# A two-block macaron layer: work moved between engines in the first attention, and reordered around the second attention and the shared expert

## The edit

In the first attention the mask and the second square of the last key block's diagonal go from VectorE to GpSimd, with a semaphore of their own; VectorE keeps the other three blocks. In the shared expert the transposes of a tile's gate are issued before the first half of the tile after next, and the product with `SW2` behind it; the last two tiles (`LATE` is 6) are stored behind the loads of the first four experts. In the second attention the first four projections are followed by the second transposes, four tiles of the values and the fifth projection, and the last three projections lie among the row scores; the fillings of the stack's padding rows are moved ahead, and one load of a stack is issued before a store. Clearing the tails of the rows of `xbuf`, two DMAs in one piece after the sums are loaded, becomes sixteen DMAs in the first eight units. At four places TensorE gets extra transposes of the identity whose results nobody reads (`keep_busy`).

```diff
@@ -327,6 +328,12 @@
+    def store_tiles(n, lo, hi):
+        for t in range(lo, hi):
+            sp.wait_ge(S["s_y"], n * T + t + 1)
+            sp.dma_start(y_dram[n][0][t * P:(t + 1) * P, :], X[:, t, :]).then_inc(S["y_stored"], 16)
@@ -347,16 +354,11 @@
             load(k, k, True)
+        store_tiles(n, LATE, T)
                 load(NB * h + k, k)
-    def store_tiles(n):
-        for t in range(T):
-            sp.wait_ge(S["s_y"], n * T + t + 1)
-            sp.dma_start(y_dram[n][0][t * P:(t + 1) * P, :], X[:, t, :]).then_inc(S["y_stored"], 16)
@@ -395,12 +397,14 @@
     sp.dma_start(WA[:, :, :], d["wa1"]).then_inc(S["attn1_in"], 16)
-    store_tiles(0)
+    store_tiles(0, 0, LATE)
-    for s in range(2):
-        sp.dma_start(slots[:, :, s, D:], bc(empty[:, s, D:], [P, NE, ROW - D], 1)).then_inc(S["init_rows"], 16)
+    def clear_slots(lo, hi):
+        for s in range(2):
+            sp.dma_start(slots[:, lo:hi, s, D:], bc(empty[:, s, D:], [P, hi - lo, ROW - D], 1)).then_inc(S["init_rows"], 16)
@@ -430,6 +434,8 @@
         max_rows(u + 2, (u + 2) % 4)
+        if u < 8:
+            clear_slots(4 * u, 4 * u + 4)
@@ -462,6 +468,12 @@
         last.then_inc(S[f"xt_psum{b}"], 1)
+    def keep_busy(n, bank):
+        for _ in range(n):
+            nc.tensor.transpose(PS[:, bank, 0:P], ident[:, :], ident[:, :])
@@ -571,6 +583,7 @@
         ff_add(1, 0)
+        keep_busy(14, 1)
@@ -639,6 +652,7 @@
                 pe.wait_ge(S["a0_v"], T)
+                keep_busy(14, 4)
@@ -652,7 +666,10 @@
-            pe.wait_ge(S["u0_e"], 4 * u + j + 1)
+            if j == TB - 1:
+                pe.wait_ge(S["u0_last"], u + 1)
+            else:
+                pe.wait_ge(S["u0_e"], 3 * u + j + 1)
@@ -728,7 +745,7 @@
     def shared(n):
-        def second_half(t):
+        def turn_gated(t):
@@ -737,6 +754,9 @@
             last.then_inc(S["s_gt_psum"], 1)
+        def second_half(t):
+            q = n * T + t
@@ -751,9 +771,10 @@
         for t in range(T):
-            second_half(t)
+            turn_gated(t)
                 first_half(n, t + 2)
+            second_half(t)
@@ -814,6 +835,9 @@
         pe.wait_ge(S["s_y"], T * (n + 1))
+        for r in range(2):
+            pe.wait_ge(S[f"g_scatter{r}"], (n + 1) * 4 * TOPK * 16)
+        keep_busy(12, 3)
@@ -825,12 +849,14 @@
     def attn1():
+        pe.wait_ge(S["y_sum"], 1)
+        keep_busy(16, 4)
         pe.wait_ge(S["attn1_in"], 16)
-        for r in range(8):
+        def project(r):
             b, half, x = r // 4, r // 2 % 2, r % 2
-            if r == 4:
-                ln_transposes(4, 1)
@@ -955,17 +981,23 @@
         for r in range(4):
+            project(r)
+        ln_transposes(4, 1)
+        for t in range(TB):
+            project_v(t)
+        project(4)
+        for r in range(4):
             row_scores(z)
-            if 8 <= z < 16 and z % 2:
-                project_v((z - 9) // 2)
-            if z == 19:
+            if z in (3, 7, 11):
+                project(5 + z // 4)
+            elif z == 19:
                 turn_maxima(0)
-            if z >= 20 and z % 2 == 0:
-                project_v(4 + (z - 20) // 2)
+            elif z >= 20 and z % 2 == 0:
+                project_v(TB + (z - 20) // 2)
@@ -1205,10 +1237,10 @@
             v.tensor_tensor(diag, diag, bc(mask[:, :], [P, MU, P], 1), ALU.mult).then_inc(S["u0_masked"], 1)
-            if 0 < j < TB - 1:
+            if j:
                 v.tensor_tensor(far, far, far, ALU.mult)
-            dve.wait_ge(S["u0_masked"], 4 * u + j + 1)
+            dve.wait_ge(S["u0_masked"], 3 * u + j + 1)
@@ -1223,10 +1255,10 @@
         for u in range(8):
-            for j in range(TB):
+            for j in range(TB - 1):
                 powers(u, j)
-                if u and j == (TB - 2 if u == 7 else TB - 1):
-                    rows(u - 1)
+            if u:
+                rows(u - 1)
@@ -1351,8 +1383,11 @@
-        for r in range(8):
+        def rest1(r):
             rest(T + r, r % 2, PS[:, 6 + r % 2:7 + r % 2, :], PT[r // 4][0][:, qk_part(r), :], 1)
+        for r in range(5):
+            rest1(r)
@@ -1458,6 +1493,8 @@
             maximum(z)
+            if z in (6, 10, 16):
+                rest1(5 + (z - 6) // 4)
@@ -1709,29 +1746,22 @@
         last.then_inc(S["stack_pad01"], 1)
-        deviation(4, 0)
-        evacuate_xt(LN_TURN[4], 0)
-        deviation(4, 1)
-        def mid_part(r):
-            split_mid(T + r, r % 2, PT[r // 4][1][:, qk_part(r), :], 1)
-        for r in range(9):
-            if r == 4:
-                evacuate_xt(LN_TURN[4], 1)
-            if r == 2:
-                mid_part(1)
-            if r < 8:
-                act.wait_ge(S["sp_psum"], T + r + 1)
-                split_high(T + r, PT[r // 4][0][:, qk_part(r), :], PS[:, 6 + r % 2:7 + r % 2, :])
-            if r and r != 2:
-                mid_part(r - 1)
+        for k in range(2):
+            act.wait_ge(S[f"y_added{k}"], 16 * NE)
         last.then_inc(S["stack_pad23"], 1)
-        act_fn(lam[:, 4:5], one[:, 0:1], ACT.Exp)
+        deviation(4, 0)
+        evacuate_xt(LN_TURN[4], 0)
+        deviation(4, 1)
+        def high_part(r):
+            act.wait_ge(S["sp_psum"], T + r + 1)
+            split_high(T + r, PT[r // 4][0][:, qk_part(r), :], PS[:, 6 + r % 2:7 + r % 2, :])
+        def mid_part(r):
+            split_mid(T + r, r % 2, PT[r // 4][1][:, qk_part(r), :], 1)
@@ -1792,8 +1822,22 @@
+        high_part(0)
+        high_part(1)
+        mid_part(0)
+        mid_part(1)
+        high_part(2)
+        high_part(3)
+        mid_part(2)
+        evacuate_xt(LN_TURN[4], 1)
+        mid_part(3)
             copy_v(t)
+        for r in range(4, 8):
+            high_part(r)
+            mid_part(r)
+        act_fn(lam[:, 4:5], one[:, 0:1], ACT.Exp)
@@ -1863,8 +1907,13 @@
+            pool.wait_ge(S["u0_square"], 8 * u + 8)
+            last = EJ[TB - 1][:, :, 0:P]
+            ch.link(p.tensor_tensor(last, last, bc(mask[:, :], [P, MU, P], 1), ALU.mult))
+            p.tensor_tensor(last, last, last, ALU.mult).then_inc(S["u0_last"], 1)
     def dispatch(n):
-        pool.wait_ge(S["init_rows"], 64 + 32 * n)
+        pool.wait_ge(S["init_rows"], 64 + 256 * n)
@@ -1901,6 +1950,7 @@
             pool.wait_ge(S[f"y_added{k}"], 16 * NE)
+        ch.link(p.memset(stack_mem[64:96, 4096:8192], 0.0))
@@ -1937,8 +1987,6 @@
-        pool.wait_ge(S["sp_parts"], T + 8)
-        ch.link(p.memset(stack_mem[64:96, 4096:8192], 0.0))
```

More of the change, by code:

```diff
@@ L157, in macaron_kernel @@
         PIECES = 7
+        LATE = 6
         PT = [[W13[:, 1024 * (3 * b + c):1024 * (3 * b + c + 1)].bitcast(BF16).rearrange("p (x t) -> p x t", x=4)
@@ L249, in macaron_kernel @@
         sp_psum sp_high sp_rest sp_mid sp_parts sp_stored00 sp_stored01 sp_stored10 sp_stored11
-        u0_scores u0_square u0_far u0_masked u0_e u0_av u0_os u0_ot u0_rec u0_rows u0_va
+        u0_scores u0_square u0_far u0_masked u0_e u0_last u0_av u0_os u0_ot u0_rec u0_rows u0_va
         att_ready0 att_ready1 wo_psum0 wo_psum1 res_done0 res_done1
@@ L419, in _ @@
             max_rows(0, 0)
+            load_unit(3)
             store_half(1, 1, 0)
-            load_unit(3)
             max_rows(1, 1)
@@ L439, in _ @@
             sp.dma_start(SW13, d["sw13"]).then_inc(S["sw13_in"], 16)
-            store_tiles(1)
+            store_tiles(1, 0, LATE)
             experts(1)
```

## The computation

```python
x = x + 0.5 * ffnA(ln(x))      # dense 256x256 + LoRA of 8 experts, top 2
x = x + attnA(ln(x))           # 16 heads of 16; a = (q.k)**4, causal, a / sum(a); q, k: RoPE, then LayerNorm
x = x + 0.5 * ffnA(ln(x))
x = x + 0.5 * moe(ln(x))
x = x + attnB(ln(x))           # 16 heads; softmax(q1.k1) - lambda * softmax(q2.k2), RMS norm per head
x = x + 0.5 * moe(ln(x))

def moe(x):                    # 32 experts, top 6, capacity 256, inner 176; shared: inner 352
    y = scatter(weights * (silu(xb @ w1) * (xb @ w3)) @ w2)
    return y + silu(x @ sw1) * (x @ sw3) @ sw2
```

## Where the time went without the edit

| what | value |
|---|---|
| time, median of 3 runs | 952.25 us (951.28 to 952.51) |
| the profiled execution: time, span | 956.09 us, 954.2 us |
| busy over the span: TensorE, VectorE, ScalarE, GpSimd | 83%, 55%, 44%, 42% |

### One profiled run, no edit

The page is one execution under the profiler, slowest core; times in us unless marked ns, Lnnn a source line. Parts: engine busy times, 40 slices in busy tenths (PEclk is TensorE's granted clock), DMA queues, the critical chain, the costliest instruction groups (busy, mean ns, idle before and its releaser), DMA issues.

```text
span 954.2 us, 13814 instructions
## 1 busy us (share of the span) xinstructions
PE 787.8 (83%) x4057; PEld 459.3 (48%) x4064; DVE 523.4 (55%) x1372; ACT 417.6 (44%) x851; POOL 405.4 (42%) x494
## 2 busy tenths in 40 slices
PE   6864778767889999965699999988975869999991
PEld 4531235445567777742243323232333647777770
DVE  5896797643123333424388898877754123333341
ACT  3256785421113333352557777766762113333330
POOL 0263000057626767660411222211274715767673
PEclk9985899778989999995799999999996989999996
DMA  8936769623378777749844334211032349777766
GB/s 251 300 105 168 212 141 309 183 82 126 131 208 166 155 157 157 157 72 119 144 99 110 80 92 91 46 24 23 5 110 75 138 138 194 156 163 156 161 116 155
DMA packets 154034, 130.54 MB, mean 137 GB/s; under 512 B 50232, under 2 KB 150136, under 8 KB 153720
## 3 DMA queue, kind: packets, MB, share of 16 engines
q1 hardware_dynamic: 130936, 102.96, 42.7%
q0 software_dynamic: 23040, 26.83, 16.0%
HBM read 78.54 MB, written 55.16 MB: 140 GB/s over the span
## 4 chain that ended last, share of the span: by engine, by line
PE 55%; DMA 11%; DVE 11%; issue 10%; ACT 6%; POOL 4%; SPq 2%; POOLq 0%; ACTq 0%; DVEq 0%
PE PS L785 8%; DMA y1b<-stack_mem,meta_i 6%; PE PS L870 6%; PE PS L886 6%; PE PS L944 6%; PE PS L726 4%; PE PS L789 4%; PE PS L801 3%; PE PS L745 3%; PE PS L804 2%; POOL y1a L1890 2%; PE PS L462 2%; PE PS L767 2%; PE PS L551 2%; DMA parts<-W 2%
## 5 line engine op out<-in xcount | busy, mean ns | idle before, releaser
L1363 DVE TENSOR_REDUCE nm<-PS 128x1 f32<-128x512 f32 x256 | 161.8, 683 | 35.9 <-PE PS L870 35.4
L1788 ACT ACTIVATE e_mem<-PS 128x512 f32<-128x512 f32 x256 | 139.2, 599 | 54.5 <-PE PS L944 53.6
L1310 DVE COPY stack_mem<-PS 128x512 f32<-128x512 f32 x64 | 44.3, 692 | 185.7 <-PE PS L767 185.7
L785 PE MATMUL PS<-stack_mem,W 128*112 128x256 f32 x512 | 139.5, 396 | 3.1 <-DVE stack_mem L1310 3.1
L1874 POOL DMA_INDIRECT xbuf<-W,idx x96 | 94.9, 989 | 93.1 <-issue 83.4
L1682 ACT ACTIVATE stack_mem<-PS,meta_w 128x256 f32<-128x256 f32 x128 | 53.8, 471 | 136.6 <-PE PS L804 136.6
L870 PE MATMUL PS<-stack_mem 96*128 96x512 bf16 x256 | 98.6, 392 | 14.4 <-DMA stack_mem<-parts 7.2
L785 PEld LDWEIGHTS PS<-stack_mem,W 128*112 128x112 f32 x512 | 86.7, 179 | 39.1 <-issue 19.9
L944 PE MATMUL PS<-stack_mem 99*128 99x512 bf16 x256 | 96.6, 383 | 3.0 <-ACT e_mem L1788 2.4
L886 PE MATMUL PS<-e_mem,VA 128*32 128x512 f32 x512 | 68.2, 605 | 0.8 <-ACT e_mem L1788 0.7
L801 PE MATMUL PS<-stack_mem,e_mem 112*128 112x256 f32 x256 | 66.0, 380 | 2.2 <-ACT stack_mem L1682 2.2
(11 more groups left out here) (211 smaller groups left out, 1337.0 us busy)
## 6 DMA issues: line engine op xcount, KB each, us to landing
stack_mem<-xbuf SPq DMA_DIRECT2D x64, 289.0 KB, 3.6
xbuf<-empty SPq DMA_DIRECT2D x2, 4624.0 KB, 27.8
parts<-W SPq DMA_DIRECT2D x64, 128.0 KB
stack_mem<-w_dram SPq DMA_DIRECT2D x128, 64.0 KB
stack_mem<-parts SPq DMA_DIRECT2D x32, 192.0 KB
stack_mem<-parts SPq DMA_DIRECT2D x64, 96.0 KB
stack_mem<-w_dram SPq DMA_DIRECT2D x64, 88.0 KB
W<-w_dram SPq DMA_DIRECT2D x1, 3080.0 KB, 17.3
```

The source lines that it names most:

```text
L785: last = mm(PS[0:IA, 2 + 2 * (k % 2) + x, 0:CAP], weights(e, c, lo, IA), XBT[k % 2][:, c, :], start=(c == 0), stop=(c == C - 1))
L1310: v.tensor_copy(XBT[k % 2], PS[:, k % 2, :].rearrange("p (c s) -> p c s", c=C)).then_inc(S["e_xbt"], 1)
L1363: v.tensor_reduce(nm[:, w % 2, x // MU, x % MU:x % MU + 1], PS[:, row_bank(z), :], AX_X, ALU.max, negate=True).then_inc(S["u1_maxed"], 1)
L1788: act_fn(E[j % 2][:, m, :], PS[:, y % 3, :], ACT.Exp, scale=SCALE1).then_inc(S["u1_exp"], 1)
```

## A guess before measuring

The prediction saw five places, each with its own limit. Its terms, 2 + 1.5 + 4 + 3 + 7 = 17.5 us off, were cut to 14 for overlaps, giving 938 us, between 929 and 947.

## Measured

New time over old: 0.9898, so faster.

| kernel | median, us | runs | ratio to before (95% interval) |
|---|---|---|---|
| before | 952.38 | 4 | |
| changed | 942.9 (940.73 to 943.76) | 4 | 0.9898 (0.9878 to 0.9917) |

The change is faster by 1.0%, 9.5 us. The two profiled executions differ by more, 954.2 and 940.8 us of span, because the one of before was slower than its median (956.09 us). So the traces tell where the time went, and the medians how much it is.

The account below looks back on a forecast made before the run.

Parts of the forecast that it names:

- First attention: First attention's unit stage: VectorE hands a mask and a square per unit to GpSimd; 2 us off, ScalarE being nearly as full.
- The failed step: First attention's units: VectorE loses two 0.68 us products per unit to GpSimd; 2 us off, not the 11 us of work.
- estimated at 1.2: First attention's units: GpSimd's new mask and square at 1.2 us each, estimated from its 256-column product of 0.685 us.
- A warmer TensorE ahead of the next LayerNorm: Block behind the first attention: added transposes may warm TensorE ahead of the LayerNorm; 1.5 us off.
- First shared expert and experts: First shared expert and experts: 1.5 us from turning the gate earlier, 2.5 us from added transposes; 4 us off.
- The warmer clock: Start of the first experts: TensorE is slow there, and the added transposes save about 2.5 us.
- Front of the second attention: Second attention's front: warmer clock and moved clearing save 4 us, three projections among the row scores cost 1; 3 net.
- the clock and the clearing: Second attention's front: a warmer clock and the clearing moved away save 4 us together.
- The three late projections: Second attention's front: three projections now among the row scores cost 1 us; 7 us in the slower case.
- Second shared expert and experts: Second shared expert and experts: 4.5 us with two stores taken out ahead of the first load, 2.5 from transposes; 7 off.
- overlaps: Whole kernel: gains overlap with the scatter and the chain of additions to memory, so 14 us off, not 17.5.

## Looking back

### Why the forecast was right, and which of its terms were not

The forecast was 938 us, between 929 and 947, faster; measured were 942.9. The main cause of the gain is the clearing of the row tails, which left the front of the second attention. While it ran there, its 132-byte packets filled the DMA engines (from 440 to 460 us 6033 of 6401 packets had under 512 bytes, nearly all of them the clearing's), one store of SyncE took 7.48 us to issue, and the stacks came late. With the clearing moved alone, in the kernel before, the time was 6.4 us lower; with the clearing alone put back into the changed kernel it was as long as before (ratio 0.9995).

Term by term, by the traces (ratios are to the kernel before; the changed kernel has two, 0.9898 and, on another chip, 0.987):

- **First attention: 2 us off were forecast; none came, and it costs.** The first output product behind it starts 2.9 us later. The failed step is that a unit gets shorter, if only in part, by what GpSimd takes over from VectorE. Before, VectorE was busy 7.60 of the 7.70 us of an undisturbed unit, but the chain of waits runs through ScalarE and TensorE and takes 7.6 us a unit without VectorE. After, it runs through VectorE alone, busy 7.93 us of a unit of 8.0. First before, then after (start us, us, what); the last line of each is the eight transposes at the end of the last unit:

```profile
114.92 0.34 ACT stack_mem L1641
...
119.06 0.64 ACT e_mem L1641
...
120.02 1.00 PE PS L663 x8
...
122.52 0.34 ACT stack_mem L1641
...
155.59 1.02 PE PS L462 x8
```

```profile
145.36 1.67 DVE e_mem L1242
147.03 1.45 DVE e_mem L1244
...
153.37 1.68 DVE e_mem L1242
...
157.62 1.90 PE PS L468 x8
```

VectorE lost two products of 0.68 us to GpSimd, but two of its squares took 1.58 and 1.56 us on average in place of 0.68, at the same moments as GpSimd's new products (1.50 and 1.37 us, estimated at 1.2): 1.78 more against 1.36 less is 0.42 us a unit. With the mask back on VectorE both took 0.68 again. The Trainium skill, page "SBUF — State Buffer", section "SBUF: two separate sides", says that a VectorE operation with two SBUF inputs and a GpSimd operation that reads SBUF exclude each other for a whole instruction. The trace agrees: a GpSimd mask from 121.1 us took 1.305 us, and the VectorE square that started at 121.2 took 1.749.

The longer unit is not the whole of the 2.9 us. From VectorE's first mask to its first mask of the last unit it is 59.9 us before and 60.0 after, because the units ahead are uneven in both traces. 2.2 us arise in the last unit, where TensorE waits for the two long squares, its clock falls to 0.50 and the eight transposes behind them take 1.90 us in place of 1.02. The other 0.7 us lie ahead of the first mask, and such starts differ from trace to trace: in the run with the clearing moved alone, with the first attention of before, the first output product starts at 159.7 us too. With the mask put back on VectorE alone the kernel took 939.02 us, a ratio of 0.9841, 3 to 5 us less than the changed kernel; only against 0.9898 is that clear of noise.

- **A warmer TensorE ahead of the next LayerNorm: 1.5 us were forecast, none came.** Its eight transposes take 1.98 us before and after.
- **First shared expert and experts: 4 us were forecast, 2.1 came by the trace.** From the last scatter's start to the first expert transposes it was 7.8 us and is 5.7. But with scatters as late as the changed kernel's the new order pays nothing: with the clearing moved alone, and so with the old order, the stretch is 5.7 as well behind a scatter at 259.5 us. It pays only behind early scatters: with the mask back on VectorE the last one starts at 257.2 us, as before, and the stretch is 5.7 in place of 7.8. So the transposes start at 265.1 us before and at 266.0 after. The forecast saw that the scatters end late; it didn't see that they would come later still. The warmer clock, 2.5 us of the forecast, isn't in that trace (the first up products take 2.05 us before and after). In four other runs with the extra transposes it is (1.12), and there it is worth what was forecast: from the first transposes to the load of the experts' sums it takes 165.0 to 165.6 us, and 167.6 to 168.5 where the products are slow. With the old shared expert put back alone, the first experts started no later (265.65 us against 265.99).
- **Front of the second attention: 3 us net were forecast, about 6 came by the trace** (1.8 up to the first store, 8.2 from there to the first row score, 3.9 lost behind it). The clearing was the mis-sized term. The forecast took the 10.02 us of the projections in the chain for what the stores waited on, and gave the clock and the clearing 4 us together. But the first store had been issued at 447.5 us, in the midst of those projections, and held SyncE until 455.0; first store to first row score went from 22.3 to 14.0 us. The three late projections, counted at 1 us, took back 3.9: the first unit came 24.0 us after the first row score in place of 20.1. With the old order put back alone it was 20.0, and the kernel took 936.26 us, a ratio of 0.9801. That order also bought nothing, since the first row score came as soon after the first store with the old one (13.9 us). The stretch is long because the last projection's split passes through VectorE, ScalarE and GpSimd (0.61, 0.64 and 1.15 us) ahead of the split of the maxima, for which TensorE waits, with its granted clock at 0.50 from 475 to 480 us.
- **Second shared expert and experts: 7 us were forecast, 8.6 came by the trace.** 6.2 of them are the stretch to the shared expert's last down product, 2.4 what follows. With the old shared expert alone the first of the two is 52.9 us in place of 47.7. Without the extra transposes the second is 181.5 us in place of 178.1, and the first up products take 2.05 us at half clock in place of 1.12; in two of the six traces with extra transposes they are slow as well.

So the sum held because errors of both signs met: the clearing gave more, the first attention and the late projections took more. That is luck in part, and so are the 3.5 us that the forecast took off its sum of 17.5 for overlaps without working them out. The steps of the traces add up to 13.4 us, and the medians differ by 9.5, so a single term is known to some microseconds only.

### What to carry to other kernels

A group's time in the chain says what was running, not what held the next step: look at the longest issue of a DMA beside its median, and at what small packets its queue already holds. Before work is moved from VectorE to GpSimd, find out by the chain of waits, and not by the busy share alone, which engine sets the pace, and whether both engines would read SBUF in the same moments; the trace shows that as a longer mean of instructions that weren't touched. Where two stages meet behind a slow serial chain, here 48 scatters at 1.28 us each, what another stage gains counts only up to that chain's end.

### What the runs showed of the hardware

- A DMA issue of SyncE, 0.60 us by the median, took 7.48 us (and 9.59 with the clearing put back) while thousands of small packets of earlier DMAs were on the same queue. The second of the clearing's own two DMAs took 7.52 us to issue, the first 0.47.
- Twelve unread transposes ahead of a set of experts often bring its first up products to full clock, but not always: with them the products took 1.12 us in eight of twelve cases (six traces, two sets of experts) and 1.90 to 2.05 in four; without them 2.05 in all six. Ahead of the second experts of the changed kernel TensorE had been idle for 0.8 us, and the clock stayed at 1.00 through the 3 us load. Ahead of its first experts TensorE had been idle for 7.7 us and the clock had fallen to 0.50.
